# A small vision tower: the z moves of each group issued from ScalarE's queue instead of the sync engine's

### What is the reference?

```python
h = x_patches @ tok_W                                  # [64, 36, 256]
n = layernorm(h)
kv = n @ latent_w + latent_b                           # [b, t, 72]
q  = einsum('btc,hcl->bhtl', n, Wd_w) + Wd_b           # 16 heads
a  = softmax(where(causal, q @ kv.T / sqrt(16), -inf))
y  = einsum('bhts,bsl->bhtl', a, kv)
z  = transpose(y, (0, 2, 1, 3)).reshape(b, t, 16 * 72)
h  = h + z @ out_w + out_b
h  = h + ffn(layernorm(h))                             # ternary weights, 8-bit activations, relu(g)^2 * u
```

### What does the change do?

The waits and the nine DMA issues of `move_z` leave the sync engine's program and stand in ScalarE's, directly behind `y_keep_rest` of the same group. Sources, targets, sizes and semaphores of the moves stay the same.

```diff
@@ sync engine
-                def move_z(g):
-                    if early(g, 1):
-                        sp.wait_ge(ow_split, 3)
-                    else:
-                        sp.wait_ge(z_lo_dve, g)
-                        sp.wait_ge(z_lo_pool, g)
-                    sp.wait_ge(y_rest, g + 1)
-                    for c in range(LC):
-                        sp.dma_start(z[:, c, :], y[c:c + 7 * LC + 1:LC, :, :]).then_inc(z_moved, 16)
-
                 def step(g, has_scores, has_values, has_out, has_q):
                     if has_q:
                         move_q(g + 1)
                     if early(g, GROUPS) and not has_q:
                         load_ffn()
-                    if has_values:
-                        move_z(g - 1)
@@ ScalarE
+                def move_z(g):
+                    if early(g, 1):
+                        act.wait_ge(ow_split, 3)
+                    else:
+                        act.wait_ge(z_lo_dve, g)
+                        act.wait_ge(z_lo_pool, g)
+                    act.wait_ge(y_rest, g + 1)
+                    for c in range(LC):
+                        act.dma_start(z[:, c, :], y[c:c + 7 * LC + 1:LC, :, :]).then_inc(z_moved, 16)
+
                 def step(g, has_scores, has_values, has_out, has_q):
...
                     if has_values:
                         y_keep_rest(g - 1)
+                        move_z(g - 1)
                     if has_scores:
                         act.wait_ge(v_turned, g + 1)
```

### What does the profiler show before the change?

How to read it: one execution, slowest core, us unless ns; L and a number is a source line. 1 busy time by engine, 2 the same in 40 slices (tenths; PEclk the granted TensorE clock), 3 DMA queues, 4 the chain that set the end, 5 groups by cost and what they waited for, 6 DMA issues and landing times. The chain is left out here.

```text
span 501.0 us, 9464 instructions
## 1 busy us (share of the span) xinstructions
PE 360.2 (72%) x3281; PEld 265.9 (53%) x3281; DVE 362.9 (72%) x798; ACT 276.0 (55%) x459; POOL 167.6 (33%) x153
## 2 busy tenths in 40 slices
PE   0987869376495989797979795877466665686564
PEld 0887768355384767585757483645323333343333
DVE  1378887755676877778695947566488989999972
ACT  2365455541846645647364636871446766766664
POOL 1755341020411423415070616201033434344441
PEclk9999898777878789899999887978875979978886
DMA  8951000021314232323333247330000000000000
GB/s 327 264 177 65 1 1 1 0 61 49 105 28 147 88 114 90 98 97 88 111 81 130 71 141 253 106 97 11 2 0 0 22 22 10 21 21 21 21 21 33
DMA packets 33403, 37.51 MB, mean 75 GB/s; under 512 B 7776, under 2 KB 32608, under 8 KB 32864
## 3 DMA queue, kind: packets, MB, share of 16 engines
q1 hardware_dynamic: 33088, 37.05, 23.2%
q10 hardware_dynamic: 288, 0.10, 0.1%
HBM read 13.55 MB, written 2.36 MB: 32 GB/s over the span
## 5 line engine op out<-in xcount | busy, mean ns | idle before, releaser
L1235 POOL TENSOR_TENSOR square<-relu 128x1024 f32<-128x1024 f32 x18 | 34.1, 1892 | 81.5 <-ACT relu L1267 81.5
L1056 POOL TENSOR_TENSOR e<-s,top 128x64 f32<-128x64 f32 (+4 forms) x40 | 21.8, 577 | 114.6 <-DVE top L941 114.6
L791 ACT ACTIVATE qp<-ps,qbias 128x288 f16<-128x288 f32 x72 | 35.9, 502 | 27.9 <-PE ps L621 27.4
L621 PE MATMUL ps<-xnT_hi,wq_hi 128*128 128x288 f16 (+1 forms) x144 | 44.6, 310 | 4.3 <-PEq L108 2.4
L711 PE MATMUL ps<-z_hi,ow_hi 128*128 128x288 f16 x144 | 43.5, 302 | 4.3 <-DVE z_lo L990 3.5
L240 POOL TENSOR_SCALAR xo<-xr 128x768 f32<-128x768 f32 x17 | 36.3, 2138 | 29.3 <-PE ps L395 29.3
L646 PE MATMUL ps<-kst,qt_memory 72*128 72x8 f16 (+3 forms) x768 | 33.0, 174 | 17.3 <-DVE qt_memory L912 17.2
L621 PE MATMUL ps<-xnT_lo,wq_hi 128*128 128x288 f16 (+1 forms) x144 | 44.5, 309 | 0.0
L898 DVE SCALAR_TENSOR_TENSOR qp<-ps,qbias,qp 128x288 f16<-128x288 f32 x72 | 35.6, 502 | 12.2 <-ACT qp L791 11.8
L621 PE MATMUL ps<-xnT_hi,wq_lo 128*128 128x288 f16 (+1 forms) x144 | 44.4, 308 | 0.0
L813 ACT COPY y<-ps 72x512 f32<-72x512 f32 x64 | 36.4, 577 | 12.8 <-PE ps L685 12.4
(11 more groups left out here) (169 smaller groups left out, 1046.5 us busy)
## 6 DMA issues: line engine op xcount, KB each, us to landing
qT_memory<-qp SPq DMA_DIRECT2D x72, 144.0 KB
z<-y SPq DMA_DIRECT2D x72, 144.0 KB
xr<-in_x_dram SPq DMA_DIRECT2D x2, 2304.0 KB, 11.7
xr<-in_x_dram SPq DMA_DIRECT2D x2, 1152.0 KB, 8.8
out_dram<-h SPq DMA_DIRECT2D x18, 128.0 KB, 1.7
wd<-in_L_attn_Wd_w_dram SPq DMA_DIRECT2D x2, 576.0 KB
z<-in_L_attn_out_w_dram SPq DMA_DIRECT2D x9, 128.0 KB
qT_memory<-in_L_ffn_w_gate_dram SPq DMA_DIRECT2D x1, 1024.0 KB, 5.4
```

Of the source, the lines that this page charges most:

```text
L621: mm = pe.matmul(ps[0:m, Q_BANKS[c % 3], 0:GT], w, xt[:, kc, bass.ds(g * GT, GT)], start=(n == 0), stop=(n == 3 * KC - 1))
L791: nc.scalar.activation(qp[:, c, 0, :], ps[:, Q_BANKS[c % 3], 0:GT], ACT.Identity, bias=qbias[:, c:c + 1]).then_inc(q_hi, 1)
L1235: pool.tensor_tensor(square[:, 1 - j, :], relu[:, :], relu[:, :], ALU.mult).then_inc(square_done, 1)
```

### How long did it take before?

| what | us |
|---|---|
| median of 3 runs | 504.31 (503.02 to 504.45) |
| profiled execution, own time | 502.95 |
| its span | 501.0 |
| busy in the span: TensorE | 360.2 (72%) |
| VectorE | 362.9 (72%) |
| ScalarE | 276.0 (55%) |
| GpSimd | 167.6 (33%) |
| mean granted TensorE clock | 0.865 of full |

### What was predicted before the run?

TensorE was taken as paced group by group by a chain through ScalarE and VectorE, which nine issues (6.2 us a group) would delay. Losses of 19.2 + 5.1 + 2.5 = 26.8 us gave 529 us, range 513 to 541 us.

### Faster or slower?

New time over old: 1.104, so slower.

The kernel went from 504.38 us to 558.06 us (555.18 to 560.76): a ratio of 1.104, interval 1.099 to 1.109, which is 53.7 us slower. The profiled execution spans 553.4 us where it was 501.0.

The account below looks back on a forecast made before the run.

Parts of the forecast that it names:

- The change makes the kernel slower, by holding ScalarE ahead of the keys: Middle stage: nine issues a group on ScalarE delay v, keys and casts; 529 us, slower given 0.94.
- Six steps with q chunks lose 3.2 us each: Middle steps: 6.2 us of issues, 3.0 us vanishing in VectorE's wait for moved q; 6 x 3.2 = 19.2 us.
- a better granted clock when TensorE idles more: Whole sum: TensorE idling more might run at a better clock, making the loss a little less than 26.8 us.
- The step without q chunks loses 5.1 us, the rest 2.5 us: Last two groups: ScalarE's 1.09 us idle leaves 5.1 us; in the last, VectorE's 2.27 us z wait leaves 2.5 us.
- The first part of the hold vanishes in VectorE's idle time: Group read: VectorE idled 3.02 us for the moved q, so 3.0 us of 6.2 us vanish, 3.2 us remain.
- The earlier z is worth nothing: Middle groups: z lands some 2 us earlier, where nobody waits for it.
- The rival in which ScalarE issues at next to no cost: Issues nearly free, earlier z shortens the last groups' waits: 502 us; faster by over 0.3% was given 0.03.
- the one with 446 ns an issue: ScalarE's nine issues cost 4.0 us a group: 6 x 1.0 + 2.9 + 0.3 = 9 us lost; no chance given.

### Why was the prediction wrong in size?

The main cause of the 53.7 us: ScalarE starts nothing behind a DMA it issues until that is issued (in a middle step it stood idle 7.53 us behind the nine issues). The nine issues stood between its copy of the last columns of y and its copy of v, the keys and the casts of the shares, and there they held it 7.4 to 9.5 us a group in the six groups that have q chunks behind them, 6.3 to 6.8 us in the last two. With all z moves back on the sync engine and ScalarE held for as long by copies that nobody reads, the kernel took 558.45 us, and with the change 558.06 us. With the nine issues on ScalarE but behind the casts it took 511.14 us. So the place of the issues in ScalarE's order cost the time; the second queue in itself cost it only so far as it made the issues, and so the hold, longer.

Point by point:

- *The change makes the kernel slower, by holding ScalarE ahead of the keys.* Right. The prediction gave 529 us, 513 to 541 us; the time is 558 us.
- *Six steps with q chunks lose 3.2 us each, 19.2 in all, a hold of 6.2 us less 3.0 us of idle time.* This is the term that failed: they lost 44.1 us, 7.35 us each. Three things are in the difference.
  - The hold was taken as 6.2 us, nine issues at the sync engine's pace. VectorE's low part of the keys ended, on average over the six groups, 2.06 us after the copy of the last columns of y before and 9.86 us after it now: the hold was 7.8 us. In each of these groups the longest issue took 1.3 to 2.2 us, and it began 0.7 to 1.7 us after the sync engine had issued its last move of q; in the last two groups, where there were no moves of q, no issue took over 0.82 us. So the long issues go with moves of q on the other queue, though not with issuing at the same moment; what holds them is not shown. The Trainium skill, DMA: Bandwidth & Descriptors, section "Issuing engines are not separate DMA queues", says that starting DMAs on several engines saves only the sequencer time to start them, "which is usually small relative to the DMA itself". Here that time was 0.61 to 2.24 us an issue and 6 to 9 us a group, and on an engine for which others wait it brought the loss.
  - The hold was set against 3.0 us of VectorE's wait for the moved q, read in one group. That was the longest of the six. Over all six, VectorE began to lay out q 4.03 us after the copy on average before and 9.78 us now: 5.75 us later, so only about 2.0 us of the hold vanished in that wait. 6 x 5.75 is 34.5 us, and these two points bring 15.3 us of the missing 24.9 us.
  - The other 9.6 us (44.1 less 34.5) were not in the sum at all; the prediction even reckoned with a better granted clock when TensorE idles more. It went the other way: over the six steps the granted clock fell from 0.91 to 0.82. As the clock has two levels, full and half (2.4 and 1.2 GHz), these means are about 28 us at the lower level before and 73 us now.

The record shows where the 9.6 us lie. Take the half of the output projection with the scores, from VectorE's first layout of q to the end of ScalarE's last copy of the projection. In the five steps that have it, it took 7.0 to 8.4 us before, always at full clock, and 8.4 to 9.4 us now, at 0.66 to 0.80: together 36.8 and 43.4 us, so 6.6 us. From there to the end of the next copy of the last columns of y, the five took 74.9 us before and 78.6 us now, so 3.6 us. The first of the six steps, which has no projection, gives back 0.5 us. The half with the scores in a middle step, before and in the change (start and end, length, busy time and count of TensorE, its weight loads, VectorE, ScalarE and GpSimd, then the granted clock, the DMA share and GB/s):

```profile
239.24:246.28 7.04, 6.23 (x141) 5.60 (x141) 4.33 (x15) 0.59 (x2) 0.00 (x0) 1.00 0.47 164
```

```profile
266.61:275.04 8.43, 8.29 (x147) 6.82 (x147) 4.32 (x16) 2.37 (x7) 0.00 (x0) 0.78 0.02 8
```

The same half with the z moves on the sync engine and ScalarE held by copies, first 3.2 us and then as long as in the change, and below them in the change with TensorE's wait filled:

```profile
245.21:252.31 7.10, 6.96 (x147) 6.18 (x147) 4.33 (x16) 2.37 (x7) 0.00 (x0) 1.00 0.37 131
```

```profile
303.71:314.29 10.58, 10.44 (x147) 7.96 (x147) 4.33 (x16) 2.38 (x7) 0.00 (x0) 0.54 0.06 21
```

```profile
265.03:272.94 7.91, 7.91 (x157) 6.95 (x154) 4.32 (x16) 2.37 (x7) 0.00 (x0) 1.00 0.04 13
```

The same 147 matmuls took 7.10 us at full clock, 8.43 at 0.78 and 10.58 at 0.54; the ten more of the last line are the end of the filler. The stretch behind, in one step before and one of the change, from the last copy of the projection to the next copy of the last columns of y:

```profile
245.68:261.38 15.70, 12.39 (x120) 9.13 (x118) 14.91 (x32) 11.35 (x23) 7.58 (x8) 1.00 0.21 56
```

```profile
274.44:291.78 17.34, 14.05 (x121) 10.06 (x120) 15.75 (x33) 11.46 (x22) 9.22 (x11) 0.90 0.22 60
```

Not every step before was like this one: two of its five such stretches ran at 0.79 and 0.83 of the clock, and one at 0.92.

Matmuls that nobody reads, put into TensorE's wait, brought the change to 551.29 us. The half with the scores then ran at full clock in all five steps and took 37.9 us in place of 43.4, though the filler ran into it (by 0.9 us in the step read); the rest of the six steps gave back a part. In that run the hold was also a little shorter (the keys' low part ended 9.40 us after the copy on average, not 9.86). In the six steps that kernel took 195.5 us, 6.4 less than the change; 2.7 of these go with the shorter hold, which leaves 3.7 us for the clock that the filler won back. So for the half with the scores the clock is shown by runs at either level; that it takes the whole 9.6 us is argued by difference. The Trainium skill, TensorE: Matmul & The Clock Gate, section "HAM oscillation — how this bites in real kernels", tells of a matmul kernel whose clock falls in each wait for data; the trace agrees, with the granted clock at 0.83 over the wait for the keys and 0.77 over the half behind it, in the middle step read.

- *The step without q chunks loses 5.1 us, the rest 2.5 us.* Right within a microsecond: 5.3 and 3.2 us. There the sync engine issued nothing beside, the nine issues held ScalarE 6.8 and 6.3 us, near the 6.2 us reckoned, and the idle time that took up a part of the hold was read from the very rows concerned.
- *The first part of the hold vanishes in VectorE's idle time.* Right in kind: with the z moves on the sync engine and ScalarE held by copies alone, 3.2 us in each group cost 7.5 us in all, 6.7 us cost 47 us.
- *The earlier z is worth nothing.* Right: in the middle steps z_hi did not wait for the moves before and does not now. The rival in which ScalarE issues at next to no cost was wrong, and so was the one with 446 ns an issue: 686 ns is the median of one issue.

### What carries over to other kernels?

A DMA issue of some 0.65 us is time of the engine that issues it, though no busy share shows it; nine in a row are 6 to 9 us in which all that stands behind them on that engine waits, so put them behind what others wait for, where the engine would idle anyway. When a hold is set against an idle time, read that idle time in every turn of the loop, not in one: the longest one flatters the sum. And when TensorE then waits several us a turn, look at the granted clock behind the wait, since the loss can be larger than the wait.

### What did the runs show of the hardware that I had not expected?

- DMA issues last longer when a second queue carries moves beside them, and not only while both issue. The nine z moves took a median of 653 ns and at most 897 ns each where the sync engine issued all; with six on the sync engine and three on ScalarE, the sync engine's took a median of 1018 ns and up to 2894 ns, and in six of eight groups its longest began after ScalarE's three had been issued. What holds them no run shows.
- ScalarE's queue runs ahead of its engine: issues that stand behind the casts in the program began at 237.96 us while the keys' instruction (237.90, 0.75 us) was still at work, with the casts after it. Such an issue waits only for its own semaphores, and holds only what stands behind it.
- Filling TensorE's wait with matmuls did not do away with the low clock. In a middle step it rose from 0.77 to full in the half with the scores and fell from 0.90 to 0.83 in the stretch of values and q chunks behind; over the six steps it went from 0.82 to 0.88.
